# Small work in other units of an attention loop, a last tile's keys first, four sum buffers and one-pass place products

### Which function is being tuned?

```python
x = x + ffn0(einsum('bct,bcd->bdt', x, w[subject]))    # layer 0: a product by subject, then a gated network (silu), 1408 wide
# layer 1, attention: 8 query heads, 4 key heads of 64, window of 256 keys and a paged cache
q, k, v = x @ Wq.T, x @ Wk.T, x @ Wv.T                  # q and k: root-mean-square norm per head, then rotation by position
k_blocks, v_blocks = new rows written into the cache
p = softmax(where(allowed, q @ k_all.T / 16, -inf));  y = (p @ v_all) @ Wo.T
# layer 1, experts: two of eight by token
top_w, top_idx = top_k(clip(y @ gate_w.T), 2);  rw = softmax(top_w)
out = y @ W.T + sum over the two of rw * (y through a sparse matrix of that expert)
x = x + out
```

### What was edited?

The diff, cut to its core. On TensorE, ScalarE and VectorE the loop's small work changes units:

```diff
@@ ScalarE, loop over units @@
-                    if at == 1:
-                        if p + 1 < PAIRS:
-                            qT_copy(p + 1)
-                        if p >= 1:
-                            oT_copy(2 * p - 1)
+                    if at == 1 and p + 1 < PAIRS:
+                        qT_copy(p + 1)
+                    if at == 3:
+                        oT_copy(2 * p)
+                        if 1 <= p < PAIRS - 1:
+                            y_copy(p - 1)
                     pT_copy(2 * n)
                     pT_copy(2 * n + 1)
                     if n + 3 < UNITS:
                         kT_copy(n + 3)
+                    if at == 1 and p >= 1:
+                        oT_copy(2 * p - 1)
                     if at == 0 and p >= 2:
                         route_exp(p - 2)
-                    if at == 3:
-                        oT_copy(2 * p)
-                        if 1 <= p < PAIRS - 1:
-                            y_copy(p - 1)
-                    if at % 2 == 0 and 0 <= low_item(n) + 1 < LATE:
-                        high_part(low_item(n) + 1)
+                    if at == 2:
+                        for item in (low_item(n - 2), low_item(n)):
+                            if 0 <= item < LATE:
+                                high_part(item)
@@ VectorE, loop over units @@
                         read_logits(p - 1)
+                        rank(p - 1)
...
-                    if at == 0 and p >= 2:
-                        choose(p - 2)
-                    if at == 1 and p >= 2:
-                        weigh(p - 2)
+                    if at == 2:
+                        for m in (n - 2, n):
+                            if low_item(m) < 0:
+                                early_low(AHEAD + m // 2)
+                            elif low_item(m) < LATE:
+                                low_part(low_item(m))
+                        if p >= 2:
+                            weigh(p - 2)
                     if at == 3 and p >= 1:
-                        rank(p - 1)
-                    if at % 2 == 0:
-                        if low_item(n) < 0:
-                            early_low(AHEAD + n // 2)
-                        elif low_item(n) < LATE:
-                            low_part(low_item(n))
+                        choose(p - 1)
@@ SP, loop over pairs @@
                 for p in range(PAIRS):
+                    if p + 2 < PAIRS:
+                        sp.wait_ge(qT_ps, p + 2)
+                        load_q(p + 2)
                     for at in (0, 2):
                         ...
-                        if at == 0 and p + 2 < PAIRS:
-                            sp.wait_ge(qT_ps, p + 2)
-                            load_q(p + 2)
```

The last tile's keys are rotated and stored ahead of its queries, and the crossing has another order on each engine (`fold_ps` and `fold_ready` take the place of the semaphores of the turned `wo` and of the fold; the keys of unit 1 get a bank of their own):

```diff
@@ VectorE, end of the last group @@
                     residual(3)
+                    if last:
+                        make_tile_constants()
                     rotate(0)
                     rotate(1)
                     rotate(2)
-                    rotate(3)
+                    if last:
+                        rotate_keys()
+                    else:
+                        rotate(3)
@@ new on VectorE @@
+                def rotate_keys():
+                    heads = end_raw[:, H:NQK, :]
+                    c, s = end_angles(G)
+                    dve.wait_ge(qkv_sq, GROUPS * TPG)
+                    pstep(dve.tensor_reduce(ssum[:, 0, :], sq[:, :].rearrange("p (h d) -> p h d", d=HD), AX, ALU.add))
+                    dve.tensor_scalar(ssum[:, 1, :], ssum[:, 0, :], 1.0 / HD, EPS, ALU.mult, ALU.add).then_inc(std_arg, 1)
+                    dve.wait_ge(qkv_copied, GROUPS * TPG + 2)
+                    pstep(dve.tensor_tensor(heads, heads, nscale[:, H:NQK, :], ALU.mult))
+                    dve.wait_ge(std_ready, GROUPS * TPG)
+                    pstep(dve.reciprocal(ssum[:, 0, :], ssum[:, 2, :]))
+                    pstep(dve.tensor_tensor(heads, heads, ssum[:, 0, H:NQK].unsqueeze(2).to_broadcast([P, G, HD]), ALU.mult))
+                    lo, hi = heads[:, :, 0:HALF], heads[:, :, HALF:HD]
+                    pstep(dve.tensor_tensor(rot_a[:, 0:G, :], lo, c, ALU.mult), dve.tensor_tensor(rot_b[:, 0:G, :], hi, s, ALU.mult),
+                          dve.tensor_tensor(rot_a[:, G:2 * G, :], hi, c, ALU.mult), dve.tensor_tensor(rot_b[:, G:2 * G, :], lo, s, ALU.mult))
+                    dve.wait_ge(kv_stored[END % 2], 16 * (GROUPS * TPG // 2))
+                    ...
+                    dve.sem_inc(qk_ready, 1)
+                def rotate_queries():
+                    ...                     # the same for the 8 heads of queries, with the roots made above
@@ VectorE, crossing @@
-                for half in range(4):
-                    early_low(half)
-                make_mask(0)
-                make_mask(1)
-                ...                          # the tile constants, now make_tile_constants()
-                qT_copy(0)
-                for half in range(4, AHEAD):
+                qT_copy(0)
+                rotate_queries()
+                make_mask(0)
+                make_mask(1)
+                for half in range(3):
                     early_low(half)
                 for s in q_stored + kv_stored:
                     dve.wait_ge(s, 16 * (GROUPS * TPG // 2) + 16)
                 for n in range(2):
                     kT_copy(n)
+                for n in range(2):
+                    early_low(3 + n)
                     masked(2 * n)
                     masked(2 * n + 1)
-                kT_copy(2)
                 normalize(0)
                 normalize(1)
+                kT_copy(2)
+                early_low(5)
@@ TensorE, crossing @@
+                turn_q(0)
                 ...                          # wo is turned; part 2 waits for the copy of the queries, whose bank it takes
-                for k in range(KT):
-                    for n in range(KT):
-                        mm = pe.matmul(bk(0)[:, k * E:(k + 1) * E], woT[...], route_w[:, n, :], ...)
-                mm.then_inc(wr_ps, 1)
-                turn_q(0)
+                fold(0)
+                fold(1)
+                turn_k(0)
+                turn_k(1)
+                score(0)
+                fold(2)
+                fold(3).then_inc(fold_ps, 1)
+                score(1)
                 pe.wait_ge(l1_consts, L1_CONSTS - 6)
                 pe.wait_ge(counts_zero, 1)
-                pe.wait_ge(wr_ready, 1)
-                for n in range(2):
-                    turn_k(n)
-                    score(n)
+                pe.wait_ge(fold_ready, WR_DONE)
                 turn_k(2)
@@ SP, last group @@
+                        if last and j == TPG - 2:
+                            sp.wait_ge(q_stored[0], 16 * (GROUPS * TPG // 2))
+                            load_q(0)
                             sp.wait_ge(qkv_ps, GROUPS * TPG)
                             sp.dma_start(wo[:, :, :], ...)     # was ahead of the stores of tile 3, now of tile 2
+                    if last:
+                        sp.wait_ge(qk_ready, KEYS_ROTATED)
+                        sp.dma_start(kv_dram[...], kv_out[:, j % 2, :])
+                        sp.wait_ge(qk_ready, QUERIES_ROTATED)
+                        sp.dma_start(q_dram[...], q_out[:, j % 2, :])
@@ GpSimd, before item 2 @@
-                pool.wait_ge(wr_ps, 1)
+                pool.wait_ge(fold_ps, WR_DONE)
```

The operands of `places` get the rounded type, the tail four sum buffers, and the first loads another order:

```diff
-        tri = place("tri", (P, P))
-        ones_sq = place("ones_sq", (P, P))
+        tri = place("tri", (P, P), F32R)
+        ones_sq = place("ones_sq", (P, P), F32R)
-        ab = place("ab", (P, 2, E))
-        counts = place("counts", (P, 2, E))
+        ab = place("ab", (P, 2, E), F32R)
+        counts = place("counts", (P, 2, E), F32R)
-        z_sb = again("z_sb", "kv_t10", (P, 2, T))
+        ZB = 4
+        z_sb = [again(f"z_sb{r}", "kv_t10", (P, T), at=r * T * 4) for r in range(2)]
+        z_sb += [again(f"z_sb{2 + r}", "qT_hi", (P, T), at=r * T * 4) for r in range(2)]
-                    if i >= 2:
-                        dve.wait_ge(z_stored[i % 2], 16 * (i // 2))
+                    if i >= ZB:
+                        dve.wait_ge(z_stored[i % ZB], 16 * (i // ZB))
@@ SP, start @@
-                sp.dma_start(kv_i[:, :], kv_lens...)
                 for c in range(KT):
                     load_weight(c)
+                sp.dma_start(kv_i[:, :], kv_lens...)
@@ ScalarE, start @@
+                load_x(act, 0)
                 act.dma_start(mr_i[:, :], ...)
                 act.dma_start(mcol_i[:, :], mask_col)
                 ...
-                load_x(act, 0)
                 act.dma_start(sig[:, :, :], importance)
```

More of the change, by code:

```diff
@@ L607, in bass_adaln_ffn_kernel, with k_bank @@
         z_ready = sem("z_ready")
-        z_stored = [sem(f"z_stored{u}") for u in range(2)]
+        z_stored = [sem(f"z_stored{u}") for u in range(ZB)]
         O_BANKS = (4, 7)
+        def k_bank(n):
+            return bk(2) if n == 1 else bk(5)
         UNITS = 2 * B
@@ L703, in group @@
```

(44 more changed lines are left out.)

106 lines of the change are left out of this document (54 added, 52 removed).

### What did one profiled run look like?

How to read it: one execution, slowest core, us unless ns; L and a number is a source line. 1 busy time by engine, 2 the same in 40 slices (tenths; PEclk the granted TensorE clock), 3 DMA queues, 4 the chain that set the end, 5 groups by cost and what they waited for, 6 DMA issues and landing times.

```text
span 972.6 us, 15063 instructions
## 1 busy us (share of the span) xinstructions
PE 885.1 (91%) x4087; PEld 630.9 (65%) x4087; DVE 654.5 (67%) x1891; ACT 383.7 (39%) x869; POOL 425.0 (44%) x478
## 2 busy tenths in 40 slices
PE   5699998999899999986999999999999986999994
PEld 5688656874687478634666566656656655888773
DVE  5763699867886799596776677777766772444342
ACT  3522232223222332383654567666655631111110
POOL 4302334444354300005544555555556424666773
PEclk7599999999999999995999999999999997999998
DMA  8645444023301410344322333344333105643662
GB/s 235 242 129 202 166 194 142 1 48 84 93 1 34 136 44 1 126 163 145 102 80 81 99 97 111 100 114 126 103 95 95 51 23 164 210 144 90 123 111 32
DMA packets 66360, 105.44 MB, mean 108 GB/s; under 512 B 29811, under 2 KB 31107, under 8 KB 66158
## 3 DMA queue, kind: packets, MB, share of 16 engines
q0 software_dynamic: 30368, 50.69, 20.5%
q1 hardware_dynamic: 34974, 52.14, 16.5%
q10 hardware_dynamic: 944, 1.74, 0.6%
HBM read 91.63 MB, written 37.49 MB: 133 GB/s over the span
## 4 chain that ended last, share of the span: by engine, by line
PE 60%; DVE 11%; DMA 11%; issue 8%; POOL 5%; ACT 3%; SPq 1%; POOLq 0%; DVEq 0%; ACTq 0%
PE bank L804 15%; PE bank L938 11%; PE bank L815 8%; DMA mine<-list_dram 6%; PE bank L955 6%; PE bank L927 5%; PE bank L918 4%; PE bank L837 3%; PE bank L897 3%; POOL out_dram L2054 3%; DMA up_raw<-in_up_t 2%; DVE raw L1629 2%; PE bank L948 1%; POOL y_in L2040 1%; DVE rot_b L1636 1%
## 5 line engine op out<-in xcount | busy, mean ns | idle before, releaser
L553 POOL DMA_INDIRECT kv_t<-kv_dram,own_new x64 | 67.0, 1047 | 147.1 <-DMA kv_dram<-kv_out 114.6
L938 PE MATMUL bank<-pT,kv_t 128*128 128x256 f32 (+1 forms) x384 | 113.4, 416 | 0.0
L837 PE MATMUL bank<-wqkv,x1T 128*128 128x512 f32 x256 | 112.1, 593 | 1.3 <-ACT x1T L1109 1.3
L536 POOL DMA_INDIRECT kv_t<-in_kv_cache,own_cache x64 | 67.6, 1056 | 92.8 <-PE bank L938 73.7
L1697 DVE CUSTOM_DVE_ANT_0 prob<-bank,mask 128x320 f32<-128x320 f32 x128 | 57.8, 487 | 64.6 <-PE bank L918 58.1
L1200 ACT ACTIVATE pT<-bank 128x384 f32<-128x384 f32 x128 | 56.0, 487 | 114.0 <-PE bank L927 113.3
L1097 ACT ACTIVATE silu<-bank,gs 128x512 f32<-128x512 f32 x44 | 30.2, 690 | 157.0 <-PE bank L804 157.0
L837 PEld LDWEIGHTS bank<-wqkv,x1T 128*128 128x128 f32 x256 | 47.7, 190 | 57.4 <-issue 57.4
L938 PEld LDWEIGHTS bank<-pT,kv_t 128*128 128x128 f32 (+1 forms) x384 | 63.1, 190 | 29.5 <-issue 21.9
L804 PE MATMUL bank<-hT_hi,gate_w 128*128 128x512 f32 x176 | 72.0, 409 | 6.9 <-DVE hdn L1540 5.3
L1273 ACT ACTIVATE zT_hi<-bank 128x512 fp32r<-128x512 f32 x44 | 26.4, 599 | 127.6 <-PE bank L1035 127.6
(11 more groups left out here) (322 smaller groups left out, 2023.5 us busy)
## 6 DMA issues: line engine op xcount, KB each, us to landing
table_dram<-wexp POOLq DMA_DIRECT2D x16, 512.0 KB, 2.9
xr<-in_x SPq DMA_DIRECT2D x4, 1024.0 KB, 6.7
yx_dram<-x SPq DMA_DIRECT2D x16, 256.0 KB, 2.3
q_dram<-q_out SPq DMA_DIRECT2D x16, 256.0 KB, 2.1
kv_dram<-kv_out SPq DMA_DIRECT2D x16, 256.0 KB, 2.3
early_stage<-table_dram SPq DMA_DIRECT2D x8, 512.0 KB, 7.8
q_t<-q_dram SPq DMA_DIRECT2D x16, 256.0 KB
stage<-table_dram SPq DMA_DIRECT2D x16, 256.0 KB, 3.4
```

Of the source, the lines that this page charges most:

```text
L536: pool.indirect_dma_start(kv_t[q % KVB][:, c, :], None, kv_cache, bass.IndirectOffsetOnAxis(own_cache[:, at:at + 1], 0), bounds_check=POOL ...
L553: pool.indirect_dma_start(kv_t[q % KVB][0:rows, c, :], None, kv_dram, bass.IndirectOffsetOnAxis(own_new[0:rows, at:at + 1], 0), bounds_che ...
L837: mm = pe.matmul(bk(2 * (j % 2) + half), x1T[:, k, j * P:(j + 1) * P], wqkv[:, k, half * T:(half + 1) * T], start=(k == 0), stop=(k == KT ...
L938: mm = pe.matmul(bk(O_BANKS[q % 2])[:, gp * 2 * P:(gp + 1) * 2 * P], kv_t[q % KVB][0:rows, c, v:v + 2 * HD], pT[0:rows, n % 2, c, :, :].re ...
```

### How fast was the old version?

| What | Value |
|---|---|
| Median of 3 runs | 975.54 us |
| Profiled execution | 974.22 us, of which the span is 972.6 us |
| TensorE busy | 885.1 us, 91% |
| VectorE busy | 654.5 us, 67% |
| ScalarE busy | 383.7 us, 39% |
| GpSimd busy | 425.0 us, 44% |
| Mean granted TensorE clock | 0.95 of full speed |

### What was predicted before the run?

The attention loop was the longest stage touched, TensorE busy 310.9 of 328.2 us, stalling in one unit of four on VectorE's late masking. Terms sum to 23.1 off 974.22: 951.1, 952.4 as median; own range 947 to 958, wide 944 to 963.

### Faster or slower?

The edit saved 2.9% of the run time.

The changed kernel takes 947.97 us (median of 4 runs, 946.16 to 948.76) beside 975.84 for the kernel before; the ratio is 0.9708, 95% interval 0.9688 to 0.9728. The forecast was 952.4, its own range 947 to 958, the wide one 944 to 963. The profiled execution has a span of 947.2 us against 972.6. The three medians of the changed kernel lie at 947.95 to 948.75, those of the kernel before at 975.84 to 980.9, from one chip to the next.

What follows compares the result with a forecast made beforehand.

Steps and rivals of the forecast that it cites:

- The stall at 1: Attention loop, second of a pair's four units: moving small VectorE work away makes masking start on time, 11.0 us won.
- What it costs at 2 and 3: Loop's third and fourth units: moved VectorE work just fits or misses by 0.3 us, put at nothing; bounds nothing to 46.
- rival 1: Loop: VectorE becomes the bound in units at 2 and 3, 0.65 us lost in each of 13 pairs, 961; chance 0.15.
- ScalarE's copies at 3: Loop, unit at 3: copies of oT and y ahead of the probabilities make keys about 0.1 us later, 1.4 us lost.
- rivals 1 and 6: The sixth: slower than before; a late second high part puts VectorE's work before the masking at 3, 998 us; chance 0.06.
- The clock: Loop, units at 2: with the stall cut to a third, half the falls to 1.2 GHz go, 3.2 us won.
- rival 5: Loop: all falls of the clock go, 3.1 us more won, 949.3; chance 0.04.
- The products and the sum buffers: Loop: one-pass float32 products of places win 3.0 us; tail: four sum buffers win 3.4 us.
- Rivals 2 and 4: Products stay at their time, 955.4, chance 0.05; GpSimd spaces the tail, only 0.4 of 3.4 won, 955.4, chance 0.05.
- The crossing: Into the loop: last tile's keys rotated first, gathers start at 442.0, first scores 2.9 us earlier; bounds 0 and 3.9.
- The start: First loads: x first on ScalarE's queue, kv_lens behind the gate weights, 1.0 us won; bounds -2.6 and +2.
- rival 3: Start: mask lists loaded behind x hold VectorE, 1.0 us not won and 2.6 lost, 956; chance 0.10.

Runs made afterwards that it cites:

- cross_back: Changed kernel with the old crossing: all twelve heads of the last tile rotated first, fold whole ahead of the scores, loads as before; 949.09 us.
- low_back: Changed kernel with the experts' low and high parts back at units 0 and 2, one in each; choosing, weighing and ranking stay moved; 947.6 us.
- stall_put: Changed kernel with eight chained scratch products of VectorE put ahead of the masking in the unit at 1; 974.58 us, 973.29 without the run left out.
- loop_back: Changed kernel with the loop's small work on VectorE, ScalarE and SyncE back where it was before, all else changed; 963.34 us.

### Why was the prediction right?

*The stall at 1* was the main term and came as worked out: 11.0 for 11.0. The removal runs show its cause: the work put back, or a microsecond of other work of VectorE ahead of the masking, brings it back, and a low part alone does not. The remaining 0.37 a unit, which the prediction left standing as the chain from masking to the next scores, was VectorE's qT_lo in that chain.

*What it costs at 2 and 3* was priced at nothing with a margin of 0.3 either way. The idle 0.29 to 0.54 left ahead of at 3 is that margin, on the good side. It was worked out for the usual unit at 2 of 8.5 us; in the first pair, where this unit takes 3.33, what rival 1 feared came true and cost 1.0. The 1.4 us counted for ScalarE's copies at 3 did not come: from the second pair on, the units at 3 are as long as before within 0.1 us in all; 0.7 was lost at 0. From the second pair on rivals 1 and 6 are out: ScalarE's two high parts run from 605.57 to 607.74, ahead of VectorE's second low part.

*The clock* is one step that was mis-sized. The prediction took half of the falls back, since "nine stalls of the same length had none"; by the trace eleven stalls were of that length (1.24 to 1.32 us), and seven of them had none. All four falls went (6.6 us by like units, where it had counted 3.2 of 6.3), which was rival 5 at a chance of 0.04. The failed inference is that a stall cut to a third leaves half of the falls. Stalls of a microsecond had three or four falls in each of three profiles; units at 1 with at most 0.4 us of idle time (ten profiles, from the second pair on, with one unit of 0.7 in cross_back) had none, nor had low_back with at most 0.7, whose one fall runs from the first pair into the second, at a wait of 1.66 us for keys.

*The products and the sum buffers* came as worked out, 0.22 us a pair and 3.22 us a tile, and undoing each costs 3.1. Rivals 2 and 4 are out.

*The crossing* is the step that failed in these profiles: "POOL may start the gathers of item 2 only behind that fold, at about the time at which it starts them now. So the loop's first scores come 2.9 us before 460.42". The keys did come first as told, at 441.37 where 442.0 was expected. But the second half of the fold, put at about 1 us, took 3.59 at the lower clock, and the gathers of item 2 started 2.42 later than before, not at the same time. Without the 1.0 us of the low parts the crossing won 0.4, near the lower bound of 0, item 2 holding it. The clock has a share in this: in its profile the kernel before had the fold at 0.92, and against cross_back, where it ran at 0.50, the changed crossing wins 2.6 to 4.0. Whether 2.9 holds on average stays open.

*The start* was put at 1.0. The lists came at 8.40 as estimated, and rival 3 is out: x itself landed after 6.1 us rather than 14.3, so the lists behind it could not be late by much. The rule of the Trainium skill (DMA: Bandwidth & Descriptors, section Queues, rings and completion order) is that each DMA engine takes the descriptors of a ring in their order, though a later one may finish its write first; the prediction's "cannot pass x" was stronger than that. This case's trace agrees with the order: x, issued at 1.15, landed at about 7.3, and VectorE waited for the lists until 8.40; the harm that the rival drew from it depended on x's old duration. Undone, the order cost 4.3, more than the upper bound of 2.

The errors of crossing (3.5 too much) and clock (3.4 too little) nearly cancel, and that was luck. The span shrank by 2.35 more than the 23.1 forecast: 0.8 from the shift at 0 and 3, 0.5 from the buffers, and 1.2 from the end of the loop, the lists and the first tile, which had no term. The other 2 us between 952.4 and 947.97 are the place of the profiled run among the runs, 1.3 below the median before and 0.8 above it after.

### What carries over to other kernels?

When a periodic stall ends at another engine's late instruction, list what that engine has ahead of it in its own order: two pieces in a row made the masking late here and one hardly did, and the next gain was one more instruction that the chain did not need. A short stall that recurs can cost more in the clock behind it, here 0.4 to 0.9 of its own length again (6.6 for 11.0, 4.6 for 10.4, 12.7 for 14.4), so price both. Work moved into a long unit meets the short one at the edge of the loop too, here the first pair. Where a first transfer is brought forward, follow what the *next* item on each queue waits for, since here the wait moved to the second item and took much of the gain with it.

### What was not expected of the hardware?

In stall_put, stalls of 1.06 to 1.46 us in the units at 1 brought four falls to the lower clock of 1.5, 1.6, 4.8 and 4.8 us; in the kernel before and in loop_back, with 0.86 to 1.14, all seven falls cost 1.5 to 1.8. The 32 narrow products of the fold took 3.96 us in one execution at a mean granted clock of 0.92 and 6.99 in two others at 0.50. And with one order of loads the DMA engines were busy 0.61 of the stretch from 2 to 8 us in one execution and 0.45 in another, and the first gate products lay 4 us apart.
